# A GRU step with its biases and input products begun directly in the gates' PSUM tiles

### What is the reference?

```python
def cell(h, x):
    gi = x @ W_ih + b_ih
    gh = h @ W_hh + b_hh
    i_r, i_z, i_n = jnp.split(gi, 3, axis=-1)
    h_r, h_z, h_n = jnp.split(gh, 3, axis=-1)
    r = jax.nn.sigmoid(i_r + h_r)
    z = jax.nn.sigmoid(i_z + h_z)
    n = jnp.tanh(i_n + r * h_n)
    h_new = (1.0 - z) * n + z * h
    return (h_new, h_new)
...
scale = jnp.mean(jnp.abs(weight))
w_t = jnp.clip(jnp.round(weight / (scale + EPS)), -1.0, 1.0)
w_ste = weight + jax.lax.stop_gradient(w_t * scale - weight)
return jnp.einsum('bsi,oi->bso', x, w_ste) + bias
```

### What was edited?

In steps 0 and 1 the r and z sums no longer pass through SBUF. TensorE spreads the biases directly into the gates' tiles of step 0, where both sides of them add up, and VectorE copies them out once; for step 1 ScalarE writes the biases into the other set of tiles. A new `direct_product` adds x's product with w_ih to the r and z tiles and puts only n's part into the input bank. It is called for step 0 before the recurrence, and for step 1 behind step 0's hidden product, ahead of step 2's input product. The matmul `keep_warm` over zeros and the later set of flags go. The first load of x is cut into two halves of two steps each, w_hz is loaded in two halves, one on each queue, h0 moves to SyncE's queue, and w_out is issued behind them without a wait. Tensor and semaphore declarations are left out of the diff; `DIRECT` is 2, `gate_bias` holds four biases in place of three, and `s_wz` is one semaphore for each half.

```diff
...
@@ -181,11 +177,17 @@
             def store(g, slot):
                 sp.dma_start(y_rows[bass.ds(g * P, P), :], y[:, slot, :]).then_inc(s_stored, 16)
 
-            load_x(0, 0)
+            def load_first_x(part, signal):
+                steps = slice(part * GROUP // 2, (part + 1) * GROUP // 2)
+                sp.dma_start(x_in[:, steps, :, :].rearrange("p t c b -> p (t c b)"),
+                             xT[:, part * GROUP // 2 * BW:(part + 1) * GROUP // 2 * BW]).then_inc(signal, 16)
+
+            load_first_x(0, s_x[0])
             sp.dma_start(wi[:, 0].rearrange("p j n -> p (j n)"), w_ih[:, 0, :]).then_inc(s_wi[0], 16)
+            sp.dma_start(h_init[:, :], h0).then_inc(s_h0, 16)
             sp.dma_start(wh[:, 0].rearrange("p j n -> p (j n)"), w_hh[:, 0, :]).then_inc(s_wh[0], 16)
-
-            sp.wait_ge(s_wi[0], 16)
+            sp.dma_start(wh_z[:, 0].rearrange("p j n -> p (j n)"), w_hz[:, 0, :]).then_inc(s_wz[0], 16)
+            load_first_x(1, s_xb)
             sp.dma_start(wt[:, :, :], w_out).then_inc(s_wo, 16)
             load_x(1, 1)
             sp.dma_start(out_bias[:, :], b_out.to_broadcast([P, D])).then_inc(s_obias, 16)
@@ -223,10 +225,9 @@
         def _(act):
 
             act.dma_start(bias_row[:, :], gate_biases.rearrange("j a n -> a (j n)")).then_inc(s_bias, 16)
-            act.dma_start(h_init[:, :], h0).then_inc(s_h0, 16)
             act.dma_start(wi[:, 1].rearrange("p j n -> p (j n)"), w_ih[:, 1, :]).then_inc(s_wi[1], 16)
             act.dma_start(wh[:, 1].rearrange("p j n -> p (j n)"), w_hh[:, 1, :]).then_inc(s_wh[1], 16)
-            act.dma_start(wh_z[:, :].rearrange("p c j n -> p c (j n)"), w_hz).then_inc(s_wz, 16)
+            act.dma_start(wh_z[:, 1].rearrange("p j n -> p (j n)"), w_hz[:, 1, :]).then_inc(s_wz[1], 16)
             act.wait_ge(s_const, 1)
 
             act.activation(table[:, :], zeros[:, 0:1], ACT.Sigmoid)
@@ -247,11 +248,10 @@
                     act.wait_ge(s_npre, HALVES * t + c + 1)
                     act.activation(addends[:, c * HW:(c + 1) * HW, 0], n_pre[:, c * HW:(c + 1) * HW, 1],
                                    ACT.Tanh).then_inc(s_addends[c], 1)
-                if not peeled(t, T - 1):
+                if not (known_below(t, DIRECT - 1) or peeled(t, T - 1)):
 
                     act.wait_ge(s_inputs, t + 2)
-                    if not known_below(t, 1):
-                        act.wait_ge(s_u, t)
+                    act.wait_ge(s_u, t)
                     seed(s + 1)
                 if known_below(t, 1):
 
@@ -265,9 +265,10 @@
                     act.wait_ge(s_y, 2 * rounds + s // GROUP)
                     seed_y()
 
+
             act.wait_ge(s_flags, 6)
-            act.wait_ge(s_inputs, 1)
-            seed(0)
+            act.wait_ge(s_gbias, 2)
+            act.activation(ps_sums[1], gate_bias[:, 1:, :], ACT.Copy).then_inc(s_seed, 1)
             for t in range(RING):
                 step(t, t, 0)
             with act.Fori(1, LOOPS + 1) as i:
@@ -286,15 +287,30 @@
                 return done
 
             def input_product(t, s, rounds):
-                if s % GROUP == 0:
+                if peeled(t, GROUP // 2):
+                    pe.wait_ge(s_xb, 16)
+                elif s % GROUP == 0:
                     pe.wait_ge(s_x[s // GROUP % 2], 16 * (rounds + 1))
-                if not known_below(t, 2):
+                if peeled(t, 2):
+
+                    pe.wait_ge(s_inputs, 1)
+                else:
                     pe.wait_ge(s_inputs, t)
                 for c in range(HALVES):
-                    if known_below(t, 1):
-                        pe.wait_ge(s_wi[c], 16)
                     done = tiles(input_bank(t), x_in[:, s % RING, c, :], wi[:, c], 0, GATES * BW,
                                  start=c == 0, stop=c == 1, seeded=False)
+                done.then_inc(s_gi, 1)
+
+            def direct_product(t):
+
+                for c in range(HALVES):
+                    if t == 0:
+                        pe.wait_ge(s_wi[c], 16)
+                    x = x_in[:, t, c, :]
+                    tiles(ps_r[t], x, wi[:, c], BW, 2 * BW)
+                    tiles(ps_z[t], x, wi[:, c], 2 * BW, 3 * BW)
+
+                    done = tiles(input_bank(t)[:, 0:BW], x, wi[:, c], 0, BW, start=t > 0 and c == 0, stop=c == 1)
                 done.then_inc(s_gi, 1)
 
             def hidden_product(t, s):
@@ -303,16 +319,16 @@
                     pe.wait_ge(s_hT, HALVES * t + c + 1)
                     if known_below(t, 1):
                         pe.wait_ge(s_wh[c], 16)
-                    if c == 0:
-                        pe.wait_ge(s_seed, t + 1)
+                    if c == 0 and not known_below(t, 1):
+                        pe.wait_ge(s_seed, t)
                     done = tiles(ps_r[s % 2], old[:, c], wh[:, c], BW, 2 * BW)
                 done.then_inc(s_rp, 1)
                 for c in range(HALVES):
                     done = tiles(ps_n[s % 2], old[:, c], wh[:, c], 0, BW)
                 done.then_inc(s_rn, 1)
-                if known_below(t, 1):
-                    pe.wait_ge(s_wz, 16)
                 for c in range(HALVES):
+                    if known_below(t, 1):
+                        pe.wait_ge(s_wz[c], 16)
                     done = tiles(ps_z[s % 2], old[:, c], wh_z[:, c], 0, BW)
                 done.then_inc(s_zp, 1)
 
@@ -336,6 +352,9 @@
 
             def step(t, s, rounds, first=None):
                 hidden_product(t, s)
+                if peeled(t, 0):
+                    pe.wait_ge(s_seed, 1)
+                    direct_product(1)
                 if not peeled(t, T - 2, T - 1):
                     input_product(t + 2, (s + 2) % RING, rounds + (s + 2) // RING)
                 if peeled(t, 1):
@@ -362,33 +381,32 @@
                     if c == HALVES - 1:
                         done.then_inc(s_yp, 1)
 
-            def spread_biases():
+            def spread(bank, first, start=False):
 
                 for j in range(BLOCKS):
-                    done = pe.matmul(ps_biases[j * B:(j + 1) * B, :], ones[0:1, 0:B],
-                                     bias_row[0:1, j * BIASES:(j + 1) * BIASES], start=True, stop=True,
-                                     tile_position=(0, j * B), skip_group_check=True)
-                done.then_inc(s_biasp, 1)
-
-            def keep_warm():
-
-                pe.matmul(ps_y, zeros[:, 0:P], zeros[:, :], start=True, stop=True, skip_group_check=True)
+                    at = j * BIASES + first * BW
+                    done = pe.matmul(bank[j * B:(j + 1) * B, :], ones[0:1, 0:B], bias_row[0:1, at:at + BW],
+                                     start=start, stop=True, tile_position=(0, j * B), skip_group_check=True)
+                return done
+
+            def set_gate_flags(i):
+                for k in range(GATES):
+                    set_flags(ps_gates[i][:, k, :])
 
             pe.wait_ge(s_const, 1)
-            for i, gates in enumerate(ps_gates):
-                for k in range(GATES):
-                    if (i, k) != BIAS_BANK:
-                        set_flags(gates[:, k, :])
+            set_gate_flags(0)
             pe.wait_ge(s_const, 2)
             pe.wait_ge(s_bias, 16)
-            spread_biases()
-            for _ in range(WARM):
-                keep_warm()
-            input_product(0, 0, 0)
-
-            pe.wait_ge(s_spread, 1)
-            set_flags(ps_gates[BIAS_BANK[0]][:, BIAS_BANK[1], :])
-            input_product(1, 1, 0)
+            for side in (0, GATES):
+                spread(ps_r[0], side + 1)
+                spread(ps_z[0], side + 2)
+            spread(ps_n[0], GATES).then_inc(s_biasp, 1)
+            spread(ps_in[:, 0:BW], 0, start=True).then_inc(s_biasp, 1)
+            set_gate_flags(1)
+
+            pe.wait_ge(s_gbias, 2)
+            pe.wait_ge(s_x[0], 16)
+            direct_product(0)
 
             for t in range(FLAG_STEP + 1):
                 step(t, t, 0)
@@ -412,10 +430,17 @@
             def take_inputs(t, s):
 
                 dve.wait_ge(s_gi, t + 1)
-                if not known_below(t, 2):
-                    dve.wait_ge(s_seed, t - 1)
+                if peeled(t, 0):
+                    dve.tensor_copy(inputs[:, s % 2, 0, :, 1], input_bank(t)[:, 0:BW]).then_inc(s_inputs, 1)
+                    return
+                if peeled(t, 1):
+                    dve.tensor_tensor(inputs[:, s % 2, 0, :, 1], input_bank(t)[:, 0:BW], gate_bias[:, 0, :],
+                                      ALU.add).then_inc(s_inputs, 1)
+                    return
+                if not peeled(t, 2):
+                    dve.wait_ge(s_seed, t - 2)
                 dve.tensor_tensor(inputs[:, s % 2, 0:GATES, :, 1], input_bank(t).rearrange("p (g e) -> p g e", g=GATES),
-                                  gate_bias[:, :, :], ALU.add).then_inc(s_inputs, 1)
+                                  gate_bias[:, 0:GATES, :], ALU.add).then_inc(s_inputs, 1)
 
             def read_out(g, rounds, slot):
 
```

(28 more changed lines are left out.)

### What does the profiler show before the change?

The page is one execution under the profiler, slowest core; times in us unless marked ns, Lnnn a source line. Parts: engine busy times, 40 slices in busy tenths (PEclk is TensorE's granted clock), DMA queues, the critical chain, the costliest instruction groups (busy, mean ns, idle before and its releaser), DMA issues.

```text
span 81.6 us, 5188 instructions
## 1 busy us (share of the span) xinstructions
PE 67.6 (83%) x2130; PEld 44.9 (55%) x2130; DVE 61.2 (75%) x319; ACT 38.0 (47%) x172; POOL 0.2 (0%) x4
## 2 busy tenths in 40 slices
PE   4999978978997799679977997799878997797640
PEld 4722656656565466456555664566556655565510
DVE  2043187999997789888898889788988797779760
ACT  0420175555456445644465556555564446444600
POOL 0000000000000000000000000000000000000000
PEclk9999999999999999999999999999999999999999
DMA  0899300400025000500051005000422001100202
GB/s 23 205 384 402 97 8 0 137 0 12 0 77 155 5 8 11 183 8 0 0 160 37 0 0 164 29 0 0 124 74 59 0 13 66 57 0 8 68 2 63
DMA packets 4986, 5.38 MB, mean 66 GB/s; under 512 B 1037, under 2 KB 4205, under 8 KB 4974
## 3 DMA queue, kind: packets, MB, share of 16 engines
q1 hardware_dynamic: 4396, 4.26, 17.2%
q10 hardware_dynamic: 578, 0.96, 3.2%
HBM read 4.17 MB, written 1.05 MB: 64 GB/s over the span
## 4 chain that ended last, share of the span: by engine, by line
PE 45%; DVE 35%; DMA 7%; ACT 5%; issue 3%; ACTq 1%
PE ps_gates L284 23%; DVE n_pre L435 11%; PE ps_in L284 11%; PE ps_y L321 9%; DVE states L449 9%; DMA wi<-w_ih 7%; DVE addends L442 6%; ACT inputs L243 5%; DVE hT L452 4%; PE ps_y L284 2%; DVE inputs L417 2%; DVE wt L482 1%; DVE w_delta L479 1%; DVE w_ternary L474 1%; PE ps_gates L334 1%
## 5 line engine op out<-in xcount | busy, mean ns | idle before, releaser
L284 PE MATMUL ps_gates<-wh,hT 128*32 128x64 f32 x992 | 21.3, 224 | 9.6 <-DVE hT L452 9.2
L284 PEld LDWEIGHTS ps_gates<-wh,hT 128*32 128x32 f32 x992 | 16.1, 109 | 20.5 <-DVE hT L452 17.8
L284 PE MATMUL ps_in<-wi,x_in 128*32 128x192 f32 x496 | 26.7, 332 | 0.1
L435 DVE TENSOR_TENSOR_SCAN n_pre<-ps_gates,inputs 128x64 f32<-128x64 f32 x64 | 15.1, 277 | 9.5 <-ACT inputs L243 8.3
L243 ACT ACTIVATE inputs<-ps_gates 128x64 f32<-128x64 f32 x32 | 7.4, 233 | 24.8 <-PE ps_gates L284 24.8
L284 PEld LDWEIGHTS ps_in<-wi,x_in 128*32 128x32 f32 x496 | 13.7, 111 | 3.4 <-DMA wi<-w_ih 0.8
L449 DVE TENSOR_TENSOR_SCAN states<-factors,addends 128x64 f32<-128x64 f32 x64 | 15.2, 279 | 0.0
L248 ACT ACTIVATE addends<-n_pre 128x32 f32<-128x32 f32 x64 | 13.3, 233 | 0.6 <-DVE n_pre L435 0.4
L236 ACT ACTIVATE ps_gates<-inputs 128x192 f32<-128x192 f32 x32 | 10.8, 337 | 4.2 <-PE ps_gates L334 4.2
L284 PE MATMUL ps_gates<-wh_z,hT 128*32 128x64 f32 x496 | 12.6, 219 | 0.0
L417 DVE TENSOR_TENSOR inputs<-ps_in,gate_bias 128x192 f32<-128x192 f32 x31 | 10.6, 341 | 1.4 <-PE ps_in L284 1.4
(11 more groups left out here) (45 smaller groups left out, 21.0 us busy)
## 6 DMA issues: line engine op xcount, KB each, us to landing
x_in<-xT SPq DMA_DIRECT2D x8, 128.0 KB, 2.5
x_res<-x_rows SPq DMA_DIRECT2D x8, 128.0 KB, 2.3
y_rows<-y SPq DMA_DIRECT2D x7, 128.0 KB
wi<-w_ih SPq DMA_DIRECT2D x1, 384.0 KB, 3.8
wi<-w_ih ACTq DMA_DIRECT2D x1, 384.0 KB, 5.4
wh<-w_hh SPq DMA_DIRECT2D x1, 256.0 KB, 5.2
wh<-w_hh ACTq DMA_DIRECT2D x1, 256.0 KB, 5.4
wh_z<-w_hz ACTq DMA_DIRECT2D x1, 256.0 KB, 5.6
```

What stands on the lines that cost most here:

```text
L284: done = pe.matmul(bank[j * B:(j + 1) * B, :], stationary, w[:, j, c0:c1], start=start, stop=stop, tile_position=(0, j * B), skip_group_ch ...
L435: dve.tensor_tensor_scan(n_pre[:, half, :].rearrange("p e k -> p (e k)"), ps_gates[s % 2][:, GATES - 1, c * BW:(c + 1) * BW], inputs[:, s ...
```

### How long did it take before?

| | before |
|---|---|
| time, median of 3 runs | 83.83 us (83.14 to 84.1) |
| time of the profiled execution | 83.53 us |
| span of the profiled execution | 81.6 us |
| TensorE matmul busy | 67.6 us (83%) |
| VectorE busy | 61.2 us (75%) |
| ScalarE busy | 38.0 us (47%) |
| chain that ended last | PE 45%, DVE 35%, DMA 7%, ACT 5% |
| bytes moved by DMA | 5.38 MB |

### What happened to the run time?

The kernel now needs 2.9% more time.

The changed kernel takes 86.3 us (median of 4 runs, 85.45 to 86.55) beside 83.75 us for the kernel before (median of 4, 83.14 to 84.1): ratio 1.029, 95% interval 1.020 to 1.039. It is slower. Now and then an execution is over 1.5% slower than the fastest of its kernel; the medians include such executions, while the ratios and intervals leave them out and so are not quotients of the medians. The profiled execution of the changed kernel took 86.55 us with a span of 84.4 us; before it was 83.53 us with 81.6 us.

The account below looks back on a forecast made before the run. The prediction took the kernel, where the change acts, to be bound by its start: 2.2 us removed, less about 0.9 for the moved product and slower TensorE, gives 1.3 us less, so 82.5 us, range 81.3 to 83.8.

Parts of the forecast that it names:

- The first product waits for w_ih, and then for 2.17 us of other work: Before the recurrence: removing flags (0.73 us) and step 1's input product (1.44 us) takes 2.17 us from the start.
- w_hh's landing near 7.6 us lets it begin near 8.0 us: Ahead of step 0: w_hh's second half lands near 7.6 us, allowing nearly all the 2.17 us; product begins near 8.0.
- Step 1's product, moved behind step 0's hidden product, costs part of the gain: Between steps 0 and 1: moved product and slower TensorE cost about 0.9 us; step 1 begins near 11.0, not 12.10.
- From there on the recurrence sets the time, and a shift passes to the end: From step 0's r product on: the recurrence sets the time, so the 1.3 us gain passes to the end.
- The strongest way to the other side: Steps 0 and 1: loads share w_hh's queues, TensorE stays slow, input products take 1.44 us each; 84.3 us, no separate chance.

### Why was the prediction wrong?

The forecast was 82.5 us (81.3 to 83.8) and a kernel that is faster; it took 86.3 us. **The main cause: TensorE waits for its own instructions.** They reach it in blocks of 256: it stops in the middle of products whose operands are there, always 256 traced instructions after the last boundary, and goes on 1.2 to 1.4 us after a packet of 16 KB has ended on the queue that the profile names "instruction". The change puts 205 traced instructions more of TensorE ahead of its loop (51 matmuls, each two weight loads and two passes, and a wait), and so moves where the blocks begin within the steps. In the first round of the loop (steps 3 to 10) TensorE then stops at four block boundaries, for 0.26 to 1.29 us, and from step 4 to step 12 it takes 19.98 us in place of 17.42 us: 2.56 us of the 2.8 us that the span grew. The kernel before, given as many instructions more in small matmuls without use and nothing of the change, takes 20.23 us there and 86.68 us in all (83.45 us without them); the changed kernel with 13 such matmuls still more, which put the boundaries back, takes 17.96 us there and 84.16 us in all.

Point by point:

- *The first product waits for w_ih, and then for 2.17 us of other work (flags and step 1's product), which the change takes out of the way.* Right. Step 0's hidden product began at 8.13 us in place of 9.99 us (10.22 us by the chain), 1.86 us sooner.
- *w_hh's landing near 7.6 us lets it begin near 8.0 us.* Right to within 0.4 us: the last half of w_hh was there at 7.99 us, and it was the one on SyncE's queue, now issued at 2.15 us in place of 1.67 us, behind h0.
- *Step 1's product, moved behind step 0's hidden product, costs part of the gain; step 1 begins near 11.0 us instead of 12.10 us.* Right in kind, too small in size. It began at 11.94 us (12.19 us by the chain). From step 0's hidden product to step 1's it took 3.81 us, where it had been 2.11 us: 1.25 us for the hidden product, 1.28 us for the direct product, 1.28 us for step 2's input product. The cost of the moved product and of slower matmuls was put at 0.9 us; the lengthening was 1.70 us. The slow TensorE was named, its cost put too low. z's matmuls in step 0 took 314 ns each, before the change 219 ns, and those of r and n 286 to 314 ns until 8.9 us. It stayed so until 12.63 us (before, until 10.12 us), where the trace's first record of the granted clock begins, at 1.00, the level of 2.4 GHz. In the changed kernel with 13 small matmuls more TensorE is fast from 7.92 us on; the hidden product takes 0.72 us there and the direct product 0.67 us. With 0.65 us for an input product all three would take about 2.0 us (an estimate from these rows), no longer than the 2.11 us between steps 0 and 1 before. By this estimate the slow matmuls cost the start's gain, and not that one more product stood there.

Those three together leave 0.16 us of gain at step 1 and none at step 4 (18.74 and 18.64 us). Alone they would have made the forecast 1.2 us or so too low, with a time near 83.7 us (an estimate: the 83.83 us before less 0.16 us), which lies within the range.

- *From there on the recurrence sets the time, and a shift passes to the end.* **This is the step that failed.** It took the rest of the kernel to last as long as before, since the products in it are the same, and put nothing in the sum for the supply of instructions. But the rest took 2.56 us more: 256 instructions take TensorE 4.1 to 4.5 us in these steps, and from crossing one boundary to being able to cross the next it took 4.4 to 5.4 us in the changed kernel, at worst 5.38 us (29.63 to 35.02 us). The kernel before crossed the boundaries from 23.55 us on at 4.31 us or less from each other, and its chain has no piece of "issue" above 0.10 us between 5 and 40 us.
- *The strongest way to the other side: loads share the queues, TensorE idles and stays slow in steps 0 and 1, 84.3 us.* The idling was there (0.83 us ahead of step 0) and so was the slow rate, but these cost the gain and 0.10 us at step 4, not more. The kernel before with only small matmuls added, in place of the warming one too, has the loads as they were and takes 86.68 us beside 83.45 us, so the loads aren't needed for the loss.

What stays open. The changed kernel with the boundaries put back is still 1.2% slower than the kernel before (interval 0.3% to 2.1%), while its profiled span is 0.2 us longer. Its chain has stops of 1.04 and 0.55 us; that without them it would be faster than the kernel before is likely from its 1.01 us lead at step 1, but not shown: no run of the change was free of stops. Nor do the runs say what sets when a packet of instructions starts: 1.1 to 1.4 us after a boundary in some cases and up to 2.97 us in others. In nearly all late cases the boundary lay behind the r and n products of its step, and the packet started 0.4 to 1.6 us after the next step's product had. The changed kernel with 26 small matmuls more was made to test this: at two boundaries the packet started early or late as this has it (1.11 and 2.39 us after), and at the third it was expected 2 us or more after and came 1.65 us after.

### What carries over to other kernels?

Count the instructions of the busiest engine, not only their time. Here its stream ran 256 of them in about 4 us, each block arrived only just in time, and matmuls added in one place, even in idle time, made it stop in another that the change doesn't touch. When a change slows steps whose code is the same, look in that engine's timeline for "issue" (idle time for which the profile shows nothing awaited) in the middle of a product, and count the instructions from one stop to the next. Before such a change is judged, shift the stream by a few instructions and measure again: here 13 matmuls that compute nothing took back 1.7 of 2.9 per cent. In the run with them TensorE was also fast 4.7 us sooner, so read from the steps which of the two a shift has done: 2.02 us came from the steps with the moved boundaries and 0.61 us from the start.

### What did the runs show of the hardware that wasn't expected?

- TensorE's stops lie at the same counts of traced instructions (193 and steps of 256 from there) in all five kernels that have any, whatever the kernel does there; the kernel before has only a gap of 0.15 us at such a count. TensorE goes on 1.2 to 1.6 us after the end of the instruction packet in every stop above 0.2 us.
- The blocks of the loop stay where TensorE can get at them: in the changed kernel no packet of TensorE's instruction queue moved between 33.6 and 54.1 us and one between 54.1 and 73.8 us, though a round of the loop has about 1080 traced instructions, and steps 12 to 28 took 33.94 us (before 33.85 us) with the same products whose instructions had cost 2.56 us between steps 4 and 12.
- With six one-row matmuls in the gap ahead of step 0's hidden product, its z matmuls took 219 ns from 8.3 us on; without them, after 0.83 us of idle time, they took 314 ns, and 192-column ones up to 528 ns until about 12 us. The column of the granted clock doesn't tell the two apart. It reads 1.00, the level of 2.4 GHz, in every stretch of both:

```profile
8.00:10.00 2.00, 1.87 (x72) 1.90 (x76) 0.52 (x3) 0.54 (x4) 0.00 (x0) 1.00 0.55 190
10.00:12.00 2.00, 2.00 (x56) 1.63 (x51) 1.12 (x7) 0.76 (x4) 0.00 (x0) 1.00 0.00 0
12.00:14.00 2.00, 2.00 (x70) 1.64 (x62) 1.32 (x7) 1.04 (x5) 0.00 (x0) 1.00 0.04 8
```

  These are stretches of the changed kernel: from and to, length, busy time of PE, PEld, DVE, ACT and POOL with counts, granted clock, DMA share, GB/s. The 1.00 ahead of 12.63 us is no measurement: the trace's first record of the clock begins there (in the kernel before at 10.12 us, with 13 small matmuls more at 7.92 us), and in each of the six kernels the hidden product's matmuls have come down to 219 ns within 0.1 us of it. That TensorE ran at the level of 1.2 GHz until then is likely from this, but no record shows it.
